# Two-layer scan-and-FFN kernel: own-token terms by GpSimd, ratios left by channel, maxima spread by TensorE, layer 0's pairs scanned first

## The edit

The pairs are scanned in another order: all four of layer 0, then all four of layer 1. The own-token terms are added to the scanned sums in place by GpSimd (`add_den`, `add_num`), and TensorE's 32 products for each pair are gone. The reciprocal and the ratio are made by channel, in `sums` and `eu`. For layer 0 the ratio is turned to tokens by four transposes (`turn_ratio`) and gated from PSUM (`gate0`); for layer 1 the tanh is turned to channels and gated there (`gate1`), which gives `xf` with no copy. The weights' maxima are turned by TensorE, reduced by VectorE and spread by a product with ones, in place of GpSimd's partition reduction. VectorE takes the arguments of batch 3 from GpSimd, GpSimd takes `own` 0 and 1 and the key-values of batch 1 from VectorE. The lists of all engines up to the end of unit 0 are put into another order.

```diff
-PAIR = [(0, 0), (0, 1), (1, 0), (0, 2), (1, 1), (0, 3), (1, 2), (1, 3)]
+PAIR = [(l, b) for l in range(2) for b in range(BATCH)]
...
+        def ratio_psum(b):
+            return psum[:, (0, 1, 2, 1)[b]].rearrange("p (t c) -> p t c", c=C)
...
+        wmaxt, wmaxa = psum[0:2, 4, 0:P], psum[:, 5, 0:2]
...
-            def weights_max():
-                pool.wait_ge(wmax_part, 2)
-                nc.gpsimd.partition_all_reduce(wmaxa, wmax, P, RMAX).then_inc(wmax_all, 1)
...
+            def add_den(n):
+                l, b = PAIR[n]
+                m = sums[:, n % SCANS, :, 1]
+                pool.wait_ge(scans_done, n + 1)
+                pool.wait_ge(exp_ready, 3 * b + 2 + l)
+                nc.gpsimd.tensor_tensor(m, m, eu[l][:, b], ALU.add).then_inc(den_added, 1)
+
+            def add_num(n):
+                m = sums[:, n % SCANS, :, 0]
+                pool.wait_ge(scans_done, n + 1)
+                pool.wait_ge(own_ready, n + 1)
+                nc.gpsimd.tensor_tensor(m, m, euv[:, n % 2], ALU.add).then_inc(num_added, 1)
...
+            bias_row_low()
+            key_values(1)
+            own(0)
             add_bias(0)
+            own(1)
+            key_values(2)
+            key_values(3)
+            w_low(0, 0)
+            add_den(0)
+            add_den(1)
+            w_low(0, 1)
+            add_num(0)
+            own(2)
+            add_num(1)
+            add_den(2)
+            row_scales(0)
+            own(3)
+            w_low(0, 2)
+            add_den(3)
+            w_low(0, 3)
+            add_num(2)
+            add_num(3)
+            hidden_scale(0)
+            row_scales(1)
...
+            add_den(4)
+            add_num(4)
+            add_den(5)
             own(6)
+            add_den(6)
+            row_scales(3)
+            add_num(5)
+            add_num(6)
             own(7)
...
+            add_den(7)
+            add_num(7)
...
-                act.wait_ge(den_ps, n + 1)
-                if n < 2:
-                    act.wait_ge(own_ready, n + 1)
-                else:
-                    act.wait_ge(own_pool, n - 1)
-                nc.scalar.activation(e, psum[:, den_bank(n)], ACT.Relu, bias=denmin[:, 0:1]).then_inc(seed_step, 1)
+                act.wait_ge(den_added, n + 1)
+                act.wait_ge(own_ready, n + 1)
+                nc.scalar.activation(eu[l][:, b], sums[:, n % SCANS, :, 1], ACT.Relu, bias=denmin[:, 0:1]).then_inc(seed_step, 1)
...
-                    if d == 0:
-                        nc.scalar.copy(dst[:, c], src).then_inc(x_ready, 1)
-                    else:
-                        nc.scalar.activation(dst[:, c], src, ACT.Identity,
-                                             bias=col(COL_BT, (d - 1) * CK + c),
-                                             scale=col(COL_G, (d - 1) * CK + c)).then_inc(x_ready, 1)
...
-            def x_high(c):
-                act.wait_ge(xt_ps, CK + c + 1)
-                nc.scalar.copy(xt_hi[B][:, c], psum[:, xt_bank(1, c)]).then_inc(x_split, 1)
-
-            def x_copy(c):
-                act.wait_ge(xlo_ready, CK + c + 1)
-                nc.scalar.copy(xf[B][:, c], psum[:, xt_bank(1, c)]).then_inc(x_ready, 2)
+                    nc.scalar.activation(dst[:, c], src, ACT.Identity,
+                                         bias=col(COL_BT, (d - 1) * CK + c),
+                                         scale=col(COL_G, (d - 1) * CK + c)).then_inc(x_ready, 1)
+
+            def x_high(g, c):
+                act.wait_ge(gate1_done, CK * g + c + 1)
+                nc.scalar.copy(xt_hi[g][:, c], xf[g][:, c]).then_inc(x_ready, 2)
...
-                    dve.wait_ge(ekv_pool, b - 1)
...
-            def own(n):
-                l, b = PAIR[n]
-                dve.wait_ge(exp_ready, 3 * b + 2 + l)
-                nc.vector.tensor_tensor(euv[:, n % 2], eu[l][:, b], kt[:, b], ALU.mult).then_inc(own_ready, 1)
...
-            def reciprocals(n):
-                b, dst, e = ratio_parts(n)
+                e, den = eu[l][:, b], sums[:, n % SCANS, :, 1]
                 dve.wait_ge(r0_ready, n + 1)
-                nc.vector.scalar_tensor_tensor(dst, psum[:, den_bank(n)], DEN_MIN, e, ALU.max, ALU.mult).then_inc(den_taken, 1)
+                nc.vector.scalar_tensor_tensor(den, den, DEN_MIN, e, ALU.max, ALU.mult).then_inc(den_taken, 1)
                 dve.wait_ge(den_taken, n + 1)
-                nc.vector.scalar_tensor_tensor(dst, dst, 2.0, e, ALU.subtract, ALU.mult).then_inc(rec_ready, 1)
+                nc.vector.scalar_tensor_tensor(den, den, 2.0, e, ALU.subtract, ALU.mult).then_inc(rec_ready, 1)
 
             def make_ratio(n):
-                b, dst, e = ratio_parts(n)
-                dve.wait_ge(num_ps, n + 1)
+                l, b = PAIR[n]
+                dve.wait_ge(num_added, n + 1)
                 dve.wait_ge(rec_ready, n + 1)
-                nc.vector.scalar_tensor_tensor(dst, psum[:, num_bank(n)], ofac[:, b:b + 1], dst, ALU.mult, ALU.mult).then_inc(ratio_ready, 1)
+                nc.vector.scalar_tensor_tensor(eu[l][:, b], sums[:, n % SCANS, :, 0], ofac[:, b:b + 1], sums[:, n % SCANS, :, 1],
+                                               ALU.mult, ALU.mult).then_inc(ratio_ready, 1)
...
+            def w0_top():
+                dve.wait_ge(wmax_turned, 1)
+                nc.vector.tensor_reduce(wtop[:], wmaxt, AX_X, ALU.max).then_inc(wtop_ready, 1)
+                dve.wait_ge(wtop_ready, 1)
+                dve.wait_ge(ident_ready, 2)
+                nc.vector.tensor_scalar(wdiag[:], ident[0:2, 0:2], wtop[:], None, ALU.mult).then_inc(wdiag_ready, 1)
...
-            def gate_and_quantise(b):
+            def gate0(b):
                 g, bb = divmod(b, BPG)
                 dve.wait_ge(tanh0_ready, b + 1)
-                dve.wait_ge(ratio_ready, PAIR.index((0, b)) + 1)
-                dve.wait_ge(wrec_ready, 1)
+                dve.wait_ge(ratio_ps, b + 1)
+                ts = slice(bb * BTT, (bb + 1) * BTT)
+                tg = slice(b * BTT, (b + 1) * BTT)
+                nc.vector.scalar_tensor_tensor(xn[g][:, ts], th[:, tg], 1.0, ratio_psum(b), ALU.add, ALU.mult).then_inc(gated, 1)
+                dve.wait_ge(gated, b + 1)
+                step(nc.vector.tensor_reduce(amx[g][:, ts], xn[g][:, ts], AX_X, ALU.max, apply_absolute_value=True))
+                nc.vector.reciprocal(arx[g][:, ts], amx[g][:, ts]).then_inc(arx_ready, 1)
...
+            def quantise_x(b):
+                g, bb = divmod(b, BPG)
+                dve.wait_ge(arx_ready, b + 1)
...
-                tg = slice(b * BTT, (b + 1) * BTT)
-                step(nc.vector.scalar_tensor_tensor(xn[g][:, ts], th[:, tg], 1.0, xn[g][:, ts], ALU.add, ALU.mult))
-                step(nc.vector.tensor_reduce(amx[g][:, ts], xn[g][:, ts], AX_X, ALU.max, apply_absolute_value=True))
-                nc.vector.reciprocal(arx[g][:, ts], amx[g][:, ts]).then_inc(arx_ready, 1)
-                dve.wait_ge(arx_ready, b + 1)
...
-            def gate1(n):
-                g, t = divmod(n, GTT)
-                dve.wait_ge(tanh1_ready, n + 1)
-                dve.wait_ge(ratio_ready, PAIR.index((1, n // BTT)) + 1)
-                nc.vector.scalar_tensor_tensor(xn[g][:, t], th[:, n], 1.0, xn[g][:, t],
-                                               ALU.add, ALU.mult).then_inc(xn_ready, 1)
+            def gate1(g, c):
+                dve.wait_ge(xt_ps, CK * g + c + 1)
+                for bb in range(BPG):
+                    dve.wait_ge(ratio_ready, PAIR.index((1, g * BPG + bb)) + 1)
+                nc.vector.scalar_tensor_tensor(xf[g][:, c].rearrange("p (b t) -> p b t", t=T),
+                                               psum[:, xt_bank(g, c)].rearrange("p (b t) -> p b t", t=T), 1.0,
+                                               eu[1][:, g * BPG:(g + 1) * BPG, c], ALU.add, ALU.mult).then_inc(gate1_done, 1)
...
-                src = xf[g][:, c]
-                if v == 1:
-                    dve.wait_ge(x_split, c + 1)
-                    src = psum[:, xt_bank(v, c)]
-                else:
-                    dve.wait_ge(x_ready, 2 * (CK * v + c + 1))
-                nc.vector.tensor_tensor(xt_lo[g][:, c], src, xt_hi[g][:, c].bitcast(F32),
+                dve.wait_ge(x_ready, 2 * (CK * v + c + 1))
+                nc.vector.tensor_tensor(xt_lo[g][:, c], xf[g][:, c], xt_hi[g][:, c].bitcast(F32),
                                         ALU.subtract).then_inc(xlo_ready, 1)
...
             arguments(0)
             arguments(1)
             condition_sum()
-            own(0)
+            arguments(2)
+            arguments(3)
+            decays()
             key_values(0)
-            decays()
-            key_values(1)
-            own(1)
             forward(0)
             w0_max(0)
+            forward(1)
+            w0_max(1)
             backward(0)
-            w0_max(1)
-            forward(1)
+            w0_top()
+            backward(1)
             forward(2)
+            w0_scales()
```

(314 more changed lines are left out.)

41 lines of the change are left out of this document (7 added, 34 removed).

## What the kernel has to compute

```python
# cond: per batch and channel
ek = exp(min(k, 30)); ekv = ek * k; euk = exp(min(u + k, 30))
nf, df = forward scans  a = a * decay + (ekv, ek)
nb, db = backward scans of the same
num = nf + nb - ekv + euk * k          # the own-token term is euk * k
den = df + db - ek + euk               # and euk
out = sigmoid(x) * num / max(den, 1e-8) * (0.8 + 0.2 * tf)
# layer 0's ffn (1024 hidden)
X1_q = round(X1 * 127 / rowmax); W_q = round(W * 127 / max|W|)
X2 = gelu(X1_q @ W1_q.T * scales + B1); out = rowquant(X2) @ W2_q.T * scales + B2
# layer 1's ffn, six times
x = gelu_exact(x @ w1.T + b1) @ w2.T + b2 + x; x = layernorm(x)
```

## The kernel as it stood

| what | before |
|---|---|
| median of 3 runs | 410.14 us (410.0 to 413.58) |
| profiled execution, its own time | 409.18 us |
| its span in the profile | 407.4 us |
| TensorE busy (matmul) | 358.6 us, 88% |
| VectorE busy | 284.3 us, 70% |
| ScalarE busy | 270.4 us, 66% |
| GpSimd busy | 45.3 us, 11% |

### Profiler output for the unedited kernel

How to read it: one execution, slowest core, us unless ns; L and a number is a source line. 1 busy time by engine, 2 the same in 40 slices (tenths; PEclk the granted TensorE clock), 3 DMA queues, 4 the chain that set the end, 5 groups by cost and what they waited for, 6 DMA issues and landing times.

```text
span 407.4 us, 5165 instructions
## 1 busy us (share of the span) xinstructions
PE 358.6 (88%) x1800; PEld 288.8 (71%) x1800; DVE 284.3 (70%) x612; ACT 270.4 (66%) x383; POOL 45.3 (11%) x59
## 2 busy tenths in 40 slices
PE   0057789768999997899999999999999999999994
PEld 0057327664678885788888888888888888888883
DVE  4999996999844593675948667594866768584423
ACT  4777479898899676375666848565683846566441
POOL 1642981141100000000000000000000000000000
PEclk9998556899999999999999999999999999999999
DMA  7730101000000002311030111102011110000101
GB/s 232 315 103 0 51 2 51 2 1 1 2 2 0 2 6 97 105 51 51 2 99 5 54 51 53 51 5 100 1 54 51 51 53 0 0 2 1 53 0 52
DMA packets 7488, 18.48 MB, mean 45 GB/s; under 512 B 803, under 2 KB 4131, under 8 KB 7206
## 3 DMA queue, kind: packets, MB, share of 16 engines
q1 hardware_dynamic: 7168, 17.96, 13.1%
q10 hardware_dynamic: 294, 0.19, 0.3%
HBM read 17.10 MB, written 1.05 MB: 45 GB/s over the span
## 4 chain that ended last, share of the span: by engine, by line
PE 68%; DVE 19%; ACT 4%; issue 3%; DMA 3%; POOL 1%; DVEq 0%; SPq 0%; ACTq 0%; POOLq 0%
PE psum L1104 30%; PE psum L1084 29%; DVE sums L661 4%; PE psum L1115 2%; PE psum L1128 2%; PE psum L1037 2%; DVE sums L645 2%; DVE sums L646 2%; PE psum L1038 1%; DMA kt<-k_ch_dram 1%; DMA stage<-w_dram 1%; PE psum L1058 1%; DVE small L695 1%; ACT pre L426 1%; DVE xn L681 1%
## 5 line engine op out<-in xcount | busy, mean ns | idle before, releaser
L456 ACT ACTIVATE gs<-psum,cols 128x512 f32<-128x512 f32 x96 | 66.0, 689 | 90.0 <-PE psum L1084 89.7
L1104 PE MATMUL psum<-h_hi,w2s 128*128 128x512 f32 x384 | 118.8, 391 | 4.1 <-DVE h_lo L779 4.1
L1084 PE MATMUL psum<-xt_hi,w1s 128*128 128x512 f32 x384 | 120.7, 395 | 0.2 <-ACT gs L456 0.2
L779 DVE TENSOR_TENSOR h_lo<-gs,h_hi 128x512 fp32r<-128x512 f32 x96 | 65.9, 688 | 47.1 <-ACT h_hi L464 45.9
L1104 PEld LDWEIGHTS psum<-h_hi,w2s 128*128 128x128 f32 x384 | 71.6, 188 | 19.5 <-DVE h_lo L779 5.0
L1084 PEld LDWEIGHTS psum<-xt_hi,w1s 128*128 128x128 f32 x384 | 70.2, 188 | 13.6 <-ACT gs L456 0.3
L1084 PE MATMUL psum<-xt_lo,w1s 128*128 128x512 f32 x192 | 74.9, 390 | 0.0
L1104 PE MATMUL psum<-h_lo,w2s 128*128 128x512 f32 x192 | 74.8, 389 | 0.0
L464 ACT CAST h_hi<-gs 128x512 fp32r<-128x512 f32 x96 | 59.4, 622 | 2.9
L1084 PEld LDWEIGHTS psum<-xt_lo,w1s 128*128 128x128 f32 x192 | 36.0, 188 | 7.6
L1104 PEld LDWEIGHTS psum<-h_lo,w2s 128*128 128x128 f32 x192 | 36.0, 188 | 7.5
(11 more groups left out here) (123 smaller groups left out, 454.3 us busy)
## 6 DMA issues: line engine op xcount, KB each, us to landing
stage<-w_dram SPq DMA_DIRECT2D x24, 512.0 KB, 3.7
w0raw<-w_dram SPq DMA_DIRECT2D x2, 1024.0 KB, 11.4
kt<-k_ch_dram SPq DMA_DIRECT2D x4, 256.0 KB, 6.0
x_tok<-x_tok_dram SPq DMA_DIRECT2D x1, 1024.0 KB, 8.9
out_dram<-xn SPq DMA_DIRECT2D x8, 128.0 KB, 1.8
condb<-cond_dram ACTq DMA_DIRECT2D x1, 128.0 KB, 5.6
b02b<-b_dram SPq DMA_DIRECT2D x1, 128.0 KB, 8.7
cols<-cols_dram ACTq DMA_DIRECT2D x1, 44.0 KB, 2.8
```

Source lines behind the costliest of these rows:

```text
L456: nc.scalar.activation(gs[:, n % RING], psum[:, n % 2], ACT.Gelu, bias=col(COL_B1, (u // 2) * HK + m)).then_inc(g_ready, 1)
L779: nc.vector.tensor_tensor(h_lo[:, n % RING], gs[:, n % RING], h_hi[:, n % RING].bitcast(F32), ALU.subtract).then_inc(hlo_ready, 1)
L1084: mm = nc.tensor.matmul(psum[:, n % 2], w1s[i % 2][:, c, part, m * P:(m + 1) * P], x[g][:, c], start=(c == 0 and part == 0 and x is xt_hi) ...
L1104: mm = nc.tensor.matmul(psum[:, y_bank(g) + c], w2s[i % 2][:, k, part, c * P:(c + 1) * P], h[:, n % RING], start=(k == 0 and part == 0 and ...
```

## Forecast, written ahead of the run

VectorE, sharing the limit with TensorE at 100 us, was taken to bound the stretch before unit 0. Gains of 6.6 us less 1.1 for a collision, plus half a microsecond for turned ratios, gave 6 us: 404 us, 80% between 397 and 412.

## On the chip

New time over old: 1.013, so slower.

The change made the kernel slower: 416.12 us median of 14 runs against 410.26 us, ratio 1.013 (95% interval 1.0105 to 1.0156), which is 5.3 us; the medians lie 5.9 us apart. The profiled execution spans 413.0 us. TensorE is busy 337.3 us where it was 358.6, GpSimd 67.2 where it was 45.3, VectorE 294.7 where it was 284.3.

A forecast was written before the change was run, and what follows sets the result against it.

The forecast's parts named there:

- VectorE is the narrow engine up to unit 0: Before unit 0's start at 107.08 us: VectorE busy 9.81 of 10 us, sharing the limit with TensorE at 100 us.
- VectorE sheds three products and takes on one batch of arguments: nothing.: VectorE before unit 0: near 2 us shed, 1.5 us added (arguments 1.13 us and a smaller step), counted as nothing.
- One collision of VectorE with GpSimd more than before, 1.1 us.: Before unit 0: GpSimd's 16 added operations hold a VectorE reciprocal step on the path once more, costing 1.1 us.
- 3.6 us less for the last pair's sums ahead of unit 0: TensorE's last-pair sums, 103.49 to 107.08 us, directly ahead of unit 0, go away: 3.6 us less.
- 3 us less for layer 1's steps moved behind the quantising: Two layer 1 pairs no longer precede batch 3's quantising: 4.2 us less, 3 counted, as they return later.
- The way to the other side, GpSimd's list as the path, 415 us.: Before unit 0: pairs wait for additions behind weight splits, reciprocals held; 4.4 us more, 415 us; slower by over 1%: 0.16.

## Looking back

### Why the prediction was wrong

**The main cause.** The change put GpSimd's work beside VectorE instructions that cannot run while GpSimd's do, and VectorE sets the pace up to unit 0. VectorE lost 17.0 us of its time so up to 165 us, where the kernel before lost 5.5. The largest single piece is the start: the change has VectorE make the arguments of batches 1 to 3 in one go, from 7.5 to 18.3 us, while GpSimd makes a bias row, key-values, two own-token products and the bias of x; 6.2 us were lost there. With nothing changed but that GpSimd starts those after VectorE's key-values of batch 0, the loss is gone and the kernel takes 408.03 us (ratio 0.9993 to before, against 1.013 for the change). That wait alone takes back the whole slowdown, but not the gain that was forecast.

**A second cause is TensorE's clock.** The products that were dropped for each pair (32 instructions in the trace) had kept TensorE busy between 20 and 110 us. Without them the rows show a granted clock of 0.73 and 0.50 in the stretches from 90 to 100 and 100 to 110 us, where they showed 1.00, and a pair of 128x512 products takes 1.03 us where it took 0.59. The kernel before had its own slow stretch (0.50 to 0.57 from 40 to 70 us), but there 16 of layer 0's 32 products of this kind ran at the slow pace, and in the change 30. 79 idle products (158 instructions) in the gaps gave back 3.5 us (412.05 us). With the later start of GpSimd as well the kernel took 405.62 us, 0.6% under the kernel before.

Point by point:

- *VectorE is the narrow engine up to unit 0, where the first of layer 1's twelve units starts.* Right: it is busy 9.89 of 10 us at 50 us, and the 6.1 us that the later start of GpSimd saved ahead of the first scan came out as 5.8 us at the end of unit 0.
- *VectorE sheds three products and takes on one batch of arguments: nothing.* This is the step that failed. It priced the arguments at the 1.13 us that they take when GpSimd is idle, and didn't ask what GpSimd now does at the same time. Two products and one batch's key-values went to GpSimd just there, and the bias row and the bias of x, which had run from 13.45 us on beside scans and reductions with no loss, came with them. VectorE lost 6.2 us there, and the time 5.6 us.
- *One collision of VectorE with GpSimd more than before, 1.1 us.* Mis-sized too: after 20 us VectorE lost 10.8 us against 5.5, so 5.3 more, at reciprocal steps of 1.64, 2.72 and 1.75 us, ratios of 1.75 us and small instructions. With the additions cut to one token these losses fell to 3.5 us and the time by 5.9 us to 408.88 us. From the first scan to the first gate of layer 1 that run saved 5.1 us, all of it busy time of VectorE; its idle time did not fall (3.62 us in the change, 4.37 us there). So the additions cost by what VectorE is held, by them or by the weight splits queued between them, and not by what it waited for them.
- *3.6 us less for the last pair's sums ahead of unit 0, and 3 us less for layer 1's steps moved behind the quantising.* Neither showed at the start of unit 0, which came 7.4 us later. With the later start of GpSimd and the idle products together it starts at 106.77 us (before 107.08) and ends 4.2 us earlier than before. The change did gain, but within unit 0 and not ahead of it: from its first product to its first addition it took 27.8 us (before 31.3). That the two terms are this gain isn't shown.
- *The way to the other side, GpSimd's list as the path, 415 us.* Its time came near by luck. Its held reciprocal steps are part of the loss; but the run whose additions stayed as they were and whose GpSimd list began 6 us later lost nothing by that: it was faster (408.03 us). The list was not the path at the start; what it did to VectorE was.
- The clock stood in no term of the sum; the idle products that raised it gave back 3.5 us.
- The sum missed by 12.1 us (404 forecast, 416.12 measured). The early hold (5.6 us), the later holds beyond the one counted (5.3 less 1.1, 4.2 us of VectorE's time) and the clock (3.5 us) make 13.3 us. This is a rough estimate, since the pieces can overlap.

The Trainium skill, page SBUF — State Buffer, section "Who interferes with whom", says that a VectorE instruction with two SBUF inputs contends with a GpSimd instruction that reads SBUF, that one in a mode that uses both ports contends with GpSimd too, and that one with at most one SBUF input outside those modes doesn't. The traces agree: scans with the decay in PSUM took 0.66 to 0.69 us beside GpSimd's work, reductions 2.26 us, while arguments and reciprocal steps were held. No row names the mode of the arguments, which have one tensor as input. The section also says that whichever issues first gets the ports for its whole instruction. It doesn't say who goes next in a row of GpSimd instructions. In the run whose GpSimd waited for the arguments only (417.2 us), a VectorE instruction waited through four of them (5.79 us); in the change itself VectorE got its turn after each.

Open: the order of the pairs wasn't tried by itself, nor the additions at full size without holding VectorE, and no run shows what decides when a waiting VectorE instruction gets its turn in a row of GpSimd instructions.

### What to carry to other kernels

When work goes to GpSimd, look at what VectorE does at that very time: instructions from SBUF to SBUF were held here (a reciprocal step took up to 2.72 us for 0.69), scans and reductions with at most one SBUF input were not (0.66 to 0.69 and 2.26 us), so put GpSimd's runs beside the latter. A single wait that shifts GpSimd's list by 6 us was worth 1.4% here. When work is taken from TensorE in a stretch with gaps, price the matmuls that stay at the lower clock too (a pair took 1.03 us for 0.59).

### What the runs showed of the hardware

- GpSimd instructions with no gap between them can hold a VectorE instruction through several of them: with GpSimd's list put behind the arguments, 5.79 us for 128x4 elements (0.16 us alone) behind operations of 2.34, 1.25, 1.25 and 1.25 us. In the run with idle products on TensorE alone a 128x512 minimum in the first 20 us took 7.43 us (0.42 us alone), beside a row of five. It isn't always so: in the row from 12.24 to 17.6 us of the change VectorE's instructions were each held about 1.0 us and got in between.
- The windows of the change show a granted clock of 1.00 between 50 and 60 us, where the pair of 128x512 products took as long (1.01 to 1.03 us) as at 95 us, where it showed 0.73. In the kernel before the column showed 0.50 there, for the same durations. The durations of the products told the slow stretch more surely than that column.
